# Half-row logits in the attention stages and turnings between expert tiles in the solver stages of a two-layer kernel on one Trainium2 core

## The chip, the core and the metric

The kernel runs on one core of one Trainium2 chip. The metric is device time in microseconds (us): the median of three executions, and beside it one execution that the hardware profiler recorded. Engines are named as the profile names them: PE (TensorE's products) with PEld (its weight loads), DVE (VectorE), ACT (ScalarE), POOL (GpSimd), SP (the engine that issues most DMAs).

## What is computed

Two layers, each an attention part and a mixture of experts, on 8 sequences of 512 rows with 128 features, all in float32. The change lies in the second layer, where both parts run at once. Its attention has 16 heads of 8 features; the softmax is causal, and the probabilities below the diagonal are not applied to the values but make a triangular system that is solved:

```python
logits = jnp.einsum('bhqd,bhkd->bhqk', q, k) * scale
causal_mask = jnp.triu(jnp.full((s, s), -jnp.inf), 1)
probs = jax.nn.softmax(logits + causal_mask, axis=-1)
L = jnp.eye(s) - jnp.tril(probs, -1)
rhs = jnp.diagonal(probs, axis1=-2, axis2=-1)[..., None] * v
A = jax.scipy.linalg.solve_triangular(L, rhs, lower=True)
```

The expert part of that layer sends each row to two of eight experts (128 to 512 features and back, a gelu between), with a capacity of 1280 rows an expert; this makes 40 tiles of 256 rows.

## The kernel before

Nothing is scheduled by a planner: each engine's order is the order of the code in its block, the engines meet at semaphores, and a block ends with a barrier. `solve_attention` walks over the keys in four blocks of 128 (`I` = 0 to 3), each with two stages in turn: `attend(I)` and `solve_block(I)`. One more `attend`, with `I` = -1, runs first.

**attend(I)** makes, for each of 8 sequences (`b`) and 8 slots (`s`, two heads each), the logits of block `I`'s queries against all keys up to there (`exp_logits`), which ACT exponentiates into `Eoff` and `Ed` (L1166, L1168). In the same pass it makes the logits of the next block's queries (`max_logits`), of which DVE takes the row maxima (L1186); these go back through memory as three bfloat16 parts and are three more rows of the next block's products. The float32 factors are split into three bfloat16 parts, so a head takes 48 rows of TensorE, and the two heads of a slot lie one above the other, at partitions 0 and 64. The queries' tiles `Qexp` and `Qmax` have zeros in the other head's rows. So each product uses all 128 rows, with one head's 128 columns at a time. The causal mask is one more product, of the identity with a mask of 128 columns a head (L1095, L1106). `sums` (L1124) multiplies the exponentials with the solved rows in float32, 32 output rows at a time; it comes after the slot's maxima, one pair of slots late. PE may run three jobs of maxima ahead of DVE (banks 4, 5, 7). At the end of each sequence DVE waits for the last sums and copies them to `RT` (L1189). For `I` = 3 there are no maxima.

**solve_block(I)** solves 128 rows for all 128 pairs of sequence and head, in four sub-blocks `c` of 32 rows (`SUB`). DVE goes through the rows (L1423, L1430) and cannot begin a sub-block before POOL has scaled its values (L1331). Before that, PE turns the probabilities of the sub-block in two groups of 16 transposes (`turn_next`, L1208), and ACT scales each of the 32 from its bank (`scale_probs`, L1304). After a sub-block, PE turns the solved rows (`turn_rows`, L1265), ACT copies them (L1319) and PE makes their contribution to the next sub-block (`later_sums`, L1274), which DVE transposes (L1382). Between these, ten expert tiles pass through PE and ACT, `TILES` = (2, 2, 3, 3) of them in the four sub-blocks: `turn` (L745), ACT's copy (L775), `up` (L756), gelu (L782), `down` (L767), copy out (L789); POOL sends the result by two indirect DMAs a tile (L800). POOL's order holds L1331 of sub-block `c` behind the sends of all tiles of sub-block `c-1`. PE's and ACT's order begins a sub-block with its turnings and scalings and then takes the tiles.

## Time and profile before

| | us |
|---|---|
| median of 3 executions (1320.98 to 1325.62) | 1322.7 |
| the profiled execution | 1323.65 |
| its span, first to last instruction | 1321.9 |
| first layer, routing and the projections, to about 484 | 484 |
| attend -1 with the block ahead of it, 484 to 539 | 55 |
| attend 0, 1, 2, 3 | 59, 88, 108, 76 |
| solve_block 0, 1, 2, 3 | 103, 103, 102, 102 |
| last stage, 1280 to 1322 | 42 |

Over the span PE is busy 953 us, DVE 836, ACT 536 and POOL 352. PE's granted clock was 0.824 of 2.4 GHz in the mean; it has two levels, 1.0 (2.4 GHz) and 0.5 (1.2 GHz). The stages are read one by one, since each has its own limit.

### The profile page before, as it was taken

The page shows a single profiled execution, that of the slowest core. Times are in us where ns is not written, and L with a number is a line of the kernel's source. Part 1 is how long each engine was busy: PE and PEld are TensorE (multiplying, and loading weights), DVE is VectorE, ACT ScalarE, POOL GpSimd, SP SyncE. Part 2 cuts the span into 40 slices and gives each one's busy share as a digit, 9 for nine tenths or more (in the row PEclk, how much of TensorE's full clock was granted, in tenths as well). Part 3 has the DMA queues.
Part 4 walks back from the last instruction along what each step waited for, and adds up shares of the span by engine and source line. Part 5 has one row for each costly group of instructions (what it writes and reads, how often), then busy time and mean ns, then how long its engine had stood idle before and what let it go on. Part 6 is the DMA issues. An engine that isn't in the chain of part 4 may idle for free. (4 is left out here: it accounts for less than half of the span.)

```text
span 1321.9 us, 24506 instructions
## 1 busy us (share of the span) xinstructions
PE 953.2 (72%) x8458; PEld 746.2 (56%) x8458; DVE 835.9 (63%) x2663; ACT 536.2 (41%) x1466; POOL 352.4 (27%) x422
## 2 busy tenths in 40 slices
PE   5377399993247406696777987769997887988754
PEld 5256299992232103466665666656666775777643
DVE  6656273221968706586976877967887872038757
ACT  2133144442423300343434535335553346965425
POOL 1177255552006617002150002240001240002240
PEclk9788699997558858796698987789996698988777
DMA  9399388873403885541213421314331313421118
GB/s 213 51 180 269 100 240 237 239 204 96 114 26 85 251 241 145 129 119 34 70 31 85 125 72 30 96 31 119 111 87 41 85 33 101 147 72 38 29 48 228
DMA packets 241803, 153.63 MB, mean 116 GB/s; under 512 B 80432, under 2 KB 226096, under 8 KB 241424
## 3 DMA queue, kind: packets, MB, share of 16 engines
q1 hardware_dynamic: 232528, 133.04, 39.3%
q0 software_dynamic: 9152, 19.02, 4.4%
q8 instruction: 68, 1.11, 0.4%
q14 instruction: 55, 0.45, 0.1%
HBM read 96.76 MB, written 55.24 MB: 115 GB/s over the span
## 5 line engine op out<-in xcount | busy, mean ns | idle before, releaser
L1186 DVE TENSOR_REDUCE mx<-banks 128x1 f32<-128x384 f32 (+3 forms) x352 | 203.2, 634 | 62.3 <-PE banks L1110 61.9
L1166 ACT ACTIVATE Eoff<-banks 128x256 f32<-128x256 f32 (+2 forms) x192 | 114.9, 599 | 86.7 <-PE banks L1095 77.6
L800 POOL DMA_INDIRECT o_dram<-step_o,step_to x80 | 83.5, 1043 | 242.9 <-ACT step_o L789 230.7
L1168 ACT ACTIVATE Ed<-banks 128x256 f32<-128x256 f32 x256 | 97.9, 382 | 110.8 <-PE banks L1095 110.8
L1106 PE MATMUL banks<-masks,identb 128*128 128x128 bf16 (+2 forms) x352 | 90.4, 257 | 58.8 <-DMA Qmax<-q_stack 47.9
L1423 DVE TENSOR_TENSOR prod<-A,Kst_Pn 128x80 f32<-128x80 f32 (+15 forms) x512 | 131.7, 297 | 0.6
L1093 PE MATMUL banks<-Qexp,Kst_Pn 128*128 128x256 bf16 x640 | 115.3, 282 | 19.0 <-DMA Qmax<-q_stack 12.7
L1430 DVE TENSOR_REDUCE A<-prod 128x8 f32<-128x80 f32 (+15 forms) x512 | 125.1, 284 | 0.0
L1110 PE MATMUL banks<-Kst_Pn,Qmax 128*128 128x128 bf16 (+3 forms) x512 | 123.3, 312 | 0.0
L1331 POOL TENSOR_TENSOR A<-A,Kst_Pn 128x256 f32<-128x256 f32 x16 | 15.6, 976 | 377.3 <-DVE Kst_Pn L1370 377.0
L756 PE MATMUL banks<-step_xT,step_w 128*128 128x256 f32 x320 | 98.6, 463 | 20.7 <-issue 15.5
L1304 ACT ACTIVATE Kst_Pn<-banks,rZ 128x32 f32<-128x32 f32 x384 | 69.9, 403 | 96.0 <-DVE rZ L1362 71.0
L596 POOL DMA_INDIRECT o_dram<-e_o,e_to x78 | 77.1, 989 | 92.0 <-DVE e_o L617 79.8
L767 PE MATMUL banks<-step_w,step_h 128*128 128x128 f32 x640 | 83.8, 285 | 20.3 <-ACT step_h L782 20.3
L587 ACT ACTIVATE e_h<-banks,e_b 128x256 f32<-128x256 f32 x156 | 63.2, 471 | 80.5 <-PE banks L557 80.5
L767 PEld LDWEIGHTS banks<-step_w,step_h 128*128 128x128 f32 x640 | 76.1, 195 | 31.8 <-ACT step_h L782 31.8
L756 PEld LDWEIGHTS banks<-step_xT,step_w 128*128 128x128 f32 x320 | 71.0, 234 | 34.3 <-issue 22.9
L1093 PEld LDWEIGHTS banks<-Qexp,Kst_Pn 128*128 128x128 bf16 x640 | 56.1, 100 | 56.1 <-issue 27.1
L1208 PE MATMUL banks<-ident_c,Ed 32*128 32x32 f32 x512 | 78.0, 322 | 11.3 <-PEq L83 11.3
L1208 PEld LDWEIGHTS banks<-ident_c,Ed 32*128 32x128 f32 x512 | 75.8, 254 | 15.2 <-issue 15.0
L1106 PEld LDWEIGHTS banks<-masks,identb 128*128 128x128 bf16 x352 | 35.5, 101 | 80.2 <-DMA Qmax<-q_stack 51.5
L557 PE MATMUL banks<-e_xT,e_w 128*128 128x256 f32 x312 | 76.1, 388 | 5.9 <-DMA e_b<-in_L_ffn_b_dram 4.6
(204 smaller groups left out, 1846.8 us busy)
## 6 DMA issues: line engine op xcount, KB each, us to landing
Kst_Pn<-k_stack SPq DMA_DIRECT2D x32, 512.0 KB, 4.2
rows_dram<-blank SPq DMA_DIRECT2D x12, 858.0 KB, 13.4
e_w<-in_L_w1T_dram SPq DMA_DIRECT2D x39, 256.0 KB, 2.9
e_w<-in_L_w2T_dram SPq DMA_DIRECT2D x39, 256.0 KB, 3.5
Qmax<-q_stack SPq DMA_DIRECT2D x64, 96.0 KB
Qexp<-q_stack SPq DMA_DIRECT2D x64, 96.0 KB
Kst_Pn<-k_stack SPq DMA_DIRECT2D x16, 384.0 KB, 4.0
step_xt<-rows_dram SPq DMA_DIRECT2D x40, 132.0 KB, 2.4
```

The costliest lines, as they stand in the source:

```text
L756: last = self.nc.tensor.matmul(self.up_banks[i][:, (hc % 2) * TS:(hc % 2 + 1) * TS], self.w1[e % 2][:, hc * P:(hc + 1) * P], self.xT[:, :] ...
L767: last = self.nc.tensor.matmul(self.down_bank[:, j * D:(j + 1) * D], self.h[:, hc, j * P:(j + 1) * P], self.w2[e % 2][:, hc, :], start=(hc ...
L800: self.nc.gpsimd.indirect_dma_start(self.o_dram, bass.IndirectOffsetOnAxis(self.to[n][:, j:j + 1], 0), self.o[n][:, j, :], None).then_inc( ...
L1093: last = nc.tensor.matmul(out, Kst[b % 2][:, s, J * P:(J + 1) * P], Qexp[b % 2][:, 2 * s:2 * s + 2, :], start=True, stop=(J < I), skip_gro ...
L1106: nc.tensor.matmul(diagonal, identb[:, :], masks[:, 0:1, :].broadcast_to([P, per_bank, P]), start=True, stop=False, skip_group_check=True)
L1110: last = nc.tensor.matmul(out[:, j * keys_ahead:(j + 1) * keys_ahead], Qmax[b % 2][:, h, :], Kst[b % 2][:, h // 2, 0:keys_ahead], start=Fa ...
L1166: nc.scalar.activation(Eoff[:, n % 4, 0:I, :, :].rearrange("p j h q -> p (j h q)"), big[n % n_big][:, 0:I * 2 * P], ACT.Exp, scale=scale)
L1168: nc.scalar.activation(Ed[:, :, :].rearrange("p (g t) q -> p g t q", g=4)[:, 2 * (n % 2):2 * (n % 2) + 2, n // 2, :], big[n % n_big][:, I ...
L1186: nc.vector.tensor_reduce(out, logits, AX_X, ALU.max, negate=True).then_inc(max_done, 1)
L1208: last = nc.tensor.transpose(out[:, i * SUB:(i + 1) * SUB], Ed[ks, :, g * TURN + i], ident[ks, ks])
L1423: nc.vector.tensor_tensor(prod[:, ds, :, 0:keys], A[:, ds, k0:k0 + keys].rearrange("p d (a k) -> p d a k", a=1).broadcast_to([P, HD // 2, ...
L1430: nc.vector.tensor_reduce(A[:, ds, k0 + keys - 2:k0 + keys], prod[:, ds, :, 0:keys], AX_X, ALU.add).then_inc(row_done, 1)
```

## The change

**attend.** `Qexp` and `Qmax` lose the zeros: they hold 8 slots instead of 16 heads, and each product takes one head's half of the rows, 0 to 50 or 64 to 114 (51 rows, 52 on the diagonal block). The two halves of `exp_logits` are written alternately, to different banks. `max_logits` now makes one job of the slots' first heads and one of their second, each wholly in one half. The mask is made with `spread`, two products of 64 columns a head; the quarter of the diagonal block that these don't reach is masked by a 52nd row, which is in the keys' padding in memory and in the first 64 columns of `Qexp` and `Qmax`. With two jobs a slot, the sums stand between them. The block ahead gets some ten short DVE instructions for this; POOL gets two in attend -1 and one in the first stage.

**solve_block.** A group of turnings and its scalings stands inside each of the first two tiles of a sub-block, between the turning of the next tile and `down`. `TILES` becomes (3, 2, 2, 3). After a sub-block's tiles PE makes 6, 8, 8 or 4 products of 256 float32 columns that nobody reads (`keep_busy`), into the banks that `turn_rows` writes next.

PE in attend 1, one slot with the sums behind it, before (`Qexp`, `Qmax`: queries; `Kst_Pn`: keys; `one`, `Apos`: sums):

```order
L1093 MATMUL banks<-Qexp,Kst_Pn 128x256 x2
L1095 MATMUL banks<-masks,identb 128x256
L1106 MATMUL banks<-masks,identb 128x128
L1110 MATMUL banks<-Kst_Pn,Qmax 128x384
L1106 MATMUL banks<-masks,identb 128x128
L1110 MATMUL banks<-Kst_Pn,Qmax 128x384
L1124 MATMUL banks<-Ed,one 32x128 x4
L1124 MATMUL banks<-Eoff,Apos 32x128 x4
```

And the same slot of the changed kernel:

```order
L1114 MATMUL banks<-Qexp,Kst_Pn 128x128 x4
L1120 MATMUL banks<-masks,spread 128x64 x4
L1134 MATMUL banks<-Kst_Pn,Qmax 128x256
L1137 MATMUL banks<-Kst_Pn,Qmax 128x128
L1143 MATMUL banks<-masks,spread 128x64 x2
L1157 MATMUL banks<-Ed,one 32x128 x4
L1157 MATMUL banks<-Eoff,Apos 32x128 x4
L1134 MATMUL banks<-Kst_Pn,Qmax 128x256
L1137 MATMUL banks<-Kst_Pn,Qmax 128x128
L1143 MATMUL banks<-masks,spread 128x64 x2
```

Three products of 256 columns became eight of 128 and 64, the maxima's columns stay 512 a head, and the sums moved ahead of the second job.

PE in solve_block 0, from its start into sub-block 1, before:

```order
L1208 MATMUL banks<-ident_c,Ed 128x32 x48
L745 MATMUL banks<-ident_c,step_xt 128x128 x2
L756 MATMUL banks<-step_xT,step_w_0 128x256 x4
L745 MATMUL banks<-ident_c,step_xt 128x128 x2
L767 MATMUL banks<-step_w_0,step_h 128x128 x8
L756 MATMUL banks<-step_xT,step_w_0 128x256 x4
L745 MATMUL banks<-ident_c,step_xt 128x128 x2
L767 MATMUL banks<-step_w_0,step_h 128x128 x8
L1265 MATMUL banks<-ident_c,A 32x128 x8
L1274 MATMUL banks<-Ed,own 32x128 x32
L1208 MATMUL banks<-ident_c,Ed 128x32 x32
```

And of the changed kernel, from the second group of turnings to the same `later_sums` (ahead of it stand one group and the first tile's `turn`, `up` and next `turn`):

```order
L1240 MATMUL banks<-ident_c,Ed 128x32 x16
L771 MATMUL banks<-step_w_0,step_h 128x128 x8
L760 MATMUL banks<-step_xT,step_w_0 128x256 x4
L749 MATMUL banks<-ident_c,step_xt 128x128 x2
L1240 MATMUL banks<-ident_c,Ed 128x32 x16
L771 MATMUL banks<-step_w_0,step_h 128x128 x8
L760 MATMUL banks<-step_xT,step_w_0 128x256 x4
L749 MATMUL banks<-ident_c,step_xt 128x128 x2
L771 MATMUL banks<-step_w_0,step_h 128x128 x8
L1296 MATMUL banks<-Ed 128x256 x6
L1302 MATMUL banks<-ident_c,A 32x128 x8
L1311 MATMUL banks<-Ed,own 32x128 x32
```

The 32 turnings ahead of the tiles went between `up` and `down` of two of them, a third tile came in, and the six unread products stand before `turn_rows`.

ACT at the start of solve_block 0, before:

```order
L1304 ACTIVATE Kst_Pn<-banks,rZ 128x32 x32
L775 COPY step_xT<-banks 128x256
L782 ACT_TABLE_LOAD
L782 ACTIVATE step_h<-banks 128x512 x2
L775 COPY step_xT<-banks 128x256
L789 COPY step_o<-banks 128x256
```

And of the changed kernel:

```order
L779 COPY step_xT<-banks 128x256
L786 ACT_TABLE_LOAD
L786 ACTIVATE step_h<-banks 128x512 x2
L779 COPY step_xT<-banks 128x256
L1341 ACTIVATE Kst_Pn<-banks,rZ 128x32 x16
L793 COPY step_o<-banks 128x256
```

The first tile no longer stands behind 32 scalings; its copy out stands behind 16.

The diff, cut to its core:

```diff
-TILES = (2, 2, 3, 3)
+TILES = (3, 2, 2, 3)
+KEEP_BUSY = (6, 8, 8, 4)
...
+HALF = P // 2
+EXP_ROWS = ROWS + 3
+DIAG_ROWS = ROWS + 4
...
                 for J in range(I + 1):
-                    out = big[n % n_big][:, J * 2 * P:(J + 1) * 2 * P]
-                    last = nc.tensor.matmul(out, Kst[b % 2][:, s, J * P:(J + 1) * P], Qexp[b % 2][:, 2 * s:2 * s + 2, :],
-                                            start=True, stop=(J < I), skip_group_check=True)
-                last = nc.tensor.matmul(out, identb[:, :], masks[:, 1:2, :].broadcast_to([P, 2, P]), start=False,
-                                        stop=True, skip_group_check=True)
+                    for hh in range(2):
+                        r = slice(HALF * hh, HALF * hh + (DIAG_ROWS if J == I else EXP_ROWS))
+                        nc.tensor.matmul(big[n % n_big][:, hh * L + J * P:hh * L + (J + 1) * P], Kst[b % 2][r, s, J * P:(J + 1) * P],
+                                         Qexp[b % 2][r, s, :], start=True, stop=(J < I), skip_group_check=True)
+                for a in range(2):
+                    for hh in range(2):
+                        r = slice(HALF * hh, HALF * (hh + 1))
+                        c0 = hh * L + I * P + a * HALF
+                        last = nc.tensor.matmul(big[n % n_big][:, c0:c0 + HALF], spread[r, a, :], masks[r, 1, :], start=False,
+                                                stop=(a == 1), skip_group_check=True)
...
+                w, hh = divmod(n, 2)
...
+                    s = w * per_bank + j
+                    if keys_now:
+                        r = slice(HALF * hh, HALF * hh + EXP_ROWS)
+                        nc.tensor.matmul(out[:, j * keys_ahead:j * keys_ahead + keys_now], Qmax[b % 2][r, s, :],
+                                         Kst[b % 2][r, s, 0:keys_now], start=(j == 0), stop=False, skip_group_check=True)
...
-                    for n in range(n_max * s // NSLOT, n_max * (s + 1) // NSLOT if ahead else 0):
+                    jobs = range(n_max * s // NSLOT, n_max * (s + 1) // NSLOT if ahead else 0)
+                    for n in jobs[:1]:
                         max_logits(b, n)
                     if now and s % 2 == n_big - 2 and (b or s > 1):
                         sums(*divmod(b * LT + s // 2 - 1, LT))
+                    for n in jobs[1:]:
+                        max_logits(b, n)
...
+            def keep_busy(c):
+                pe.wait_ge(row_done, ops * c + 1)
+                for i in range(KEEP_BUSY[c]):
+                    nc.tensor.matmul(wide[:, half * (i % 2):half * (i % 2) + 2 * P], Ed[:, 0, :], Ed[:, 0:2, :].rearrange("p h q -> p (h q)"),
+                                     start=True, stop=True, skip_group_check=True)
...
-                if c + 1 < NSUB:
-                    turn_next(c + 1)
-                for k in tiles[c]:
+                for i, k in enumerate(tiles[c]):
                     if k == tiles[0].start:
                         steps.turn(pe, k)
                     steps.up(pe, k)
                     if k + 1 < tiles[-1].stop:
                         steps.turn(pe, k + 1)
+                    if c + 1 < NSUB and i < per_sub:
+                        turn_next(per_sub * (c + 1) + i)
                     steps.down(pe, k)
+                keep_busy(c)
                 turn_rows(c)
```

## Rows read from the trace of the kernel before

**Rows 1.** Stages: window, us, each engine's busy time (instructions), granted clock, DMA share, GB/s.

```profile
539.00:598.00 59.00, 54.49 (x595) 36.94 (x595) 47.11 (x78) 24.59 (x64) 0.00 (x0) 0.93 0.49 126
598.00:701.00 103.00, 76.80 (x596) 66.19 (x596) 81.22 (x309) 41.83 (x145) 31.32 (x46) 0.77 0.16 42
701.00:789.00 88.00, 80.11 (x979) 51.53 (x979) 68.98 (x142) 43.44 (x129) 0.00 (x0) 0.95 0.37 99
...
892.00:1000.00 108.00, 99.36 (x1299) 65.14 (x1299) 86.04 (x142) 57.09 (x129) 0.00 (x0) 0.96 0.35 98
...
1102.00:1178.00 76.00, 75.22 (x1360) 58.07 (x1360) 5.53 (x8) 67.46 (x129) 0.00 (x0) 0.97 0.42 123
```

**Rows 2.** Groups of DVE instructions in attend 1: busy, mean ns | idle before, releaser.

```profile
L1186 DVE TENSOR_REDUCE mx<-banks 128x1 f32<-128x384 f32 x128 | 62.5, 549 | 14.7 <-PE banks L1110 14.7
L1189 DVE COPY RT<-banks 128x512 f32<-128x512 f32 x8 | 5.5, 692 | 4.6 <-PE banks L1124 4.6
```

**Rows 3.** The same view, DVE in attend 0 and attend 2.

```profile
L1186 DVE TENSOR_REDUCE mx<-banks 128x2 f32<-128x512 f32 x64 | 40.7, 685 | 17.2 <-PE banks L1110 16.8
...
L1186 DVE TENSOR_REDUCE mx<-banks 128x1 f32<-128x512 f32 x128 | 79.6, 682 | 16.1 <-PE banks L1110 16.1
```

**Rows 4.** PE in attend 1 by time: start, length, instruction [idle before].

```profile
705.24 0.31 PE L1106 MATMUL banks<-masks,identb 128*128 128x128 bf16 x1
705.34 0.52 PE L1110 MATMUL banks<-Kst_Pn,Qmax 128*128 128x384 bf16 x1
...
706.22 0.66 PE L1124 MATMUL banks<-Ed,one 128*32 128x128 f32 x8
...
707.23 0.39 PE L1093 MATMUL banks<-Qexp,Kst_Pn 128*128 128x256 bf16 x2
...
709.49 0.39 PE L1093 MATMUL banks<-Qexp,Kst_Pn 128*128 128x256 bf16 x2
...
709.83 0.22 PE L1106 MATMUL banks<-masks,identb 128*128 128x128 bf16 x1
709.89 0.33 PE L1110 MATMUL banks<-Kst_Pn,Qmax 128*128 128x384 bf16 x1
...
711.19 0.43 PE L1124 MATMUL banks<-Ed,one 128*32 128x128 f32 x8
...
711.76 0.39 PE L1093 MATMUL banks<-Qexp,Kst_Pn 128*128 128x256 bf16 x2
```

**Rows 5.** DVE in solve_block 0 by time, its waits at sub-blocks 1 and 3.

```profile
626.45 0.43 DVE L1358 TENSOR_TENSOR A<-A,later_term 128x256 f32<-128x256 f32 x1 [5.90 <-POOL A L1331]
...
677.75 0.43 DVE L1358 TENSOR_TENSOR A<-A,later_term 128x256 f32<-128x256 f32 x1 [7.91 <-POOL A L1331]
```

**Rows 6.** PE in solve_block 0 by time.

```profile
598.70 7.27 PE L1208 MATMUL banks<-ident_c,Ed 32*128 32x32 f32 x48 [4.22 <-PEq L83]
...
675.38 1.95 PE L1274 MATMUL banks<-Ed,own 96*32 96x128 f32 x64 [0.73 <-ACT own L1319]
...
681.84 1.89 PE L756 MATMUL banks<-step_xT,step_w 128*128 128x256 f32 x8
...
686.31 1.89 PE L756 MATMUL banks<-step_xT,step_w 128*128 128x256 f32 x8
```

**Rows 7.** ACT at the start of solve_block 0, and POOL's last steps of sub-block 0.

```profile
605.56 5.82 ACT L1304 ACTIVATE Kst_Pn<-banks,rZ 128x32 f32<-128x32 f32 x32 [14.27 <-DVE rZ L1362]
...
622.57 0.37 ACT L789 COPY step_o<-banks 128x256 f32<-128x256 f32 x1 [1.88 <-PE banks L767]
...
625.48 0.86 POOL L1331 TENSOR_TENSOR A<-A,Kst_Pn 128x256 f32<-128x256 f32 x1
```

**Rows 8.** Three stretches of solve_block 0, as in rows 1.

```profile
599.00:606.00 7.00, 7.00 (x49) 6.88 (x49) 5.84 (x11) 0.44 (x3) 1.84 (x4) 0.50 0.23 58
...
647.00:658.00 11.00, 10.17 (x104) 8.83 (x104) 8.81 (x33) 3.20 (x14) 0.00 (x0) 0.50 0.71 163
663.00:690.00 27.00, 23.71 (x210) 20.74 (x210) 18.89 (x72) 9.96 (x22) 15.58 (x22) 1.00 0.12 33
```

More of the change, by code:

```diff
@@ L1162, in _ @@
                 act.wait_ge(exp_mm, n + 1)
+                logits = big[n % n_big][:, :].rearrange("p (h k) -> p h k", h=2)
                 if I:
@@ L1297, in _, with scale_probs @@
         def _(act):
-            def scale_probs(c):
-                act.wait_ge(rz_ready, c + 1)
-                for g in range(per_sub * c, per_sub * (c + 1)):
-                    act.wait_ge(probs_turned, g)
-                    for i in range(TURN):
-                        q = g * TURN + i
-                        last = nc.scalar.activation(Pn[:, q, :], bank[g % 2][:, i * SUB:(i + 1) * SUB], ACT.Copy, scale=rZ[:, q:q + 1])
-                    last.then_inc(probs_scaled, 1)
+            def scale_probs(g):
+                act.wait_ge(rz_ready, g // per_sub + 1)
+                act.wait_ge(probs_turned, g)
+                for i in range(TURN):
+                    q = g * TURN + i
+                    last = nc.scalar.activation(Pn[:, q, :], bank[g % 2][:, i * SUB:(i + 1) * SUB], ACT.Copy, scale=rZ[:, q:q + 1])
+                last.then_inc(probs_scaled, 1)
             for c in range(NSUB):
-                if c + 1 < NSUB:
-                    scale_probs(c + 1)
-                for k in tiles[c]:
+                for i, k in enumerate(tiles[c]):
                     if k == tiles[0].start:
@@ L1315, in _ @@
                         steps.keep_turned(act, k + 1)
+                    if c + 1 < NSUB and i < per_sub:
+                        scale_probs(per_sub * (c + 1) + i)
                     steps.keep_out(act, k)
@@ L1613, in blank_second @@
                     def blank_second(sp):
-                        sp.wait_ge(pad_set, 1)
+                        sp.wait_ge(pad_set, 2)
                         for b in range(B):
```

100 lines of the change are left out of this document (59 added, 41 removed).

## The prediction

> **What bounds the kernel now.** I read the stages first [rows 1], then DVE's groups by line in the attends [rows 2, 3], PE by time in attend 1 [rows 4], and the waits by time in solve_block 0 [rows 5 to 7]. Until 539 us the change touches only some short fills, so the sum is made in the eight stages from 539 to 1280.
>
> In attends 0 to 2 no engine is alone the bound. PE is busy 80.11 of 88 us in attend 1, DVE 68.98, ACT 43.44 [rows 1]. DVE's time in that stage is 62.5 us of maxima, 5.5 of copies, 14.7 of waiting for the maxima's products and 4.6 of waiting for the last sums of a sequence [rows 2]: 87.3 together. So DVE is always either working or waiting for PE, and a shorter PE shortens the stage until DVE is never idle. In attend 3 there are no maxima; PE is busy 75.22 of 76 us and ACT 67.46 [rows 1], so ACT is next there.
>
> In a solve_block DVE is the chain: 81.22 busy of 103 us, PE 76.80, ACT 41.83 [rows 1]. DVE loses 5.90 us at sub-block 1 and 7.91 at sub-block 3, both times to POOL's scaling L1331 [rows 5], which stands behind the sends of the tiles before it. The chain in sub-block 0 is: 48 turnings on PE from 598.70 to 605.97 [rows 6], 32 scalings on ACT from 605.56 to 611.38, only then the first tile's work on ACT, the copy out of the second tile ending at 622.94, L1331 at 625.48 [rows 7], DVE at 626.45 [rows 5].
>
> **Attends, part by part.** A pair of slots in attend 1, at full clock, takes 2.27 us on PE (709.49 to 711.76), of which the sums are 0.57 (711.19 to 711.76) and each slot 0.85; exponentials' logits and mask are 0.34 of a slot (709.49 to 709.83) and the two heads' maxima the remaining 0.51 [rows 4]. The change does not make the maxima shorter: a head's job has 384 columns and twice 64 of mask before and after, and all of it lies in one half, so the products of a job go through the same rows one after the other; the next job, in the other half, is queued behind it. The exponentials' logits do alternate between halves. If two neighbours run side by side, 0.34 becomes 0.17, and the pair 2 x (0.17 + 0.51) + 0.57 = 1.93.
>
> That tiles run side by side at all is shown for columns: later_sums' 64 records of 128 columns take 1.95 us [rows 6], 0.030 each, where one of 128 columns took 0.06 at the full clock (709.83 to 709.89) [rows 4]. No row shows two halves of rows together. The Trainium skill (TensorEngine Tiling (Array Packing), Theoretical Speedup) gives up to 2x for products of 64 rows or fewer, which would halve the maxima too, a pair of about 1.4 us on PE. The same skill (TensorE: Matmul & The Clock Gate, Part 3) says that products start and end strictly in order, which with jobs wholly in one half leaves the maxima as they are; DVE would bound the stage by either.
>
> DVE needs 68.0 us for 32 pairs, 2.12 a pair [rows 2], more than PE's 1.93. So DVE becomes the bound, and of 2.27 only 0.15 a pair goes, 4.8 us. The 4.6 us at the ends of sequences [rows 2] should go too: the sums now stand ahead of a slot's second job, so they are done one job earlier. That makes 9.4; taken 10, since a little of the first slots' time goes as well; bounds 4.8 (the waits at the sequences' ends stay) and 12.5 (32 pairs and eight such waits are 77.2 of the 88; of the other 10.8, start and end, a quarter goes too). Attend 2 has 86.04 us of DVE in 108 [rows 1], with 79.6 of maxima and 16.1 of waits [rows 3]; by the same half of DVE's 22 idle us, -11 (bounds -5, -15). Attend 0 has one job a slot, so its sums don't move relative to a second one, and its idle time is 59 - 47.11 = 11.9 [rows 1], most of it ahead of the first maximum; taken -3 (0 to -5). Attend 3 falls from PE towards ACT's 67.46: at most -5 within the stage's ends, taken -4. Sum -28.
>
> **The clock in the attends.** Each attend begins at the lower clock (1.2 GHz): at 705.24 a product of 128 columns takes 0.10, at 706.22 the sums take 1.01 instead of 0.57, and at 709.49 it is at the upper one (2.4 GHz) [rows 4]. Being busy is not all that raises it: from 599 to 606 PE was busy 7.00 of 7 us with 32-row turnings, granted clock 0.50; from 647 to 658, with turn_rows, the 64-row products of later_sums and turnings, 10.17 of 11 at 0.50; from 663 to 690, with full-row products, 23.71 of 27 at 1.00 [rows 8]. After the change the attends' logits use 51 rows. I take a somewhat later rise in attends 0 to 2: some 6 us more at the lower clock in each, at about half loss, +8 together (bounds 0 and the rivals below). Attends: -28 + 8 = **-20**. Ten short DVE instructions and three POOL ones ahead of attend -1 and in the first stage: +1 (0 to +3); the first stage's lies beside transfers.
>
> **Solver, per block.** A tile takes 4.47 us of PE at the full clock (681.84 to 686.31), a group of 16 turnings 7.27 / 3 = 2.42 [rows 6], 16 scalings 2.91 [rows 7].
> - Sub-block 1's wait. The first tile starts without 32 turnings (4.85) and 32 scalings (5.82) ahead of it, but both still stand in the first two tiles, and a third tile is ahead of L1331. The groups overlap partly with the tile's other engine. About -5 by the earlier start, +4.5 to +6 by the third tile: taken +1, bounds -2 and +4.5 (the whole tile).
> - Sub-block 2: of DVE's 103 - 81.22 = 21.8 us of idle time [rows 1] the waits at 1 and 3 leave 8.0 for the start, sub-block 2 and the ends; tiles at 2 end no later than before: taken -1, bounds 0 and -2.
> - Sub-block 3's wait is 7.91 [rows 5]. There stand two tiles in sub-block 2 instead of three, 4.47 less, and the groups of turnings, 4.85 on PE and 5.82 on ACT, no longer delay the first tile. Together more than 7.91; -7, bounds -4.5 and -7.9. What is late next is DVE's own rows.
> - Turnings inside tiles put 32-row products between full-row ones; rows 8 show 0.50 where turnings are dense. A lower clock in some tiles: +2, bounds 0 and +5.
> - The unread products cost 1.89 / 4 = 0.47 each [rows 6] (an `up` is four such products), 26 of them 12.3 us a block. PE is idle 103 - 76.80 = 26.2 us a block [rows 1], and they stand where PE waits for DVE's rows. Taken at nothing. Without that cover they delay turn_rows, up to 0.47 to 3.8 us a sub-block.
>
> Sum -5 a block, x 4 = **-20**, bounds -36 (all of the waits at 2 and 3) and +12 (third tile unhidden, nothing gained at 2, tiles at the lower clock).
>
> **Sum.** The profiled execution took 1323.65, 0.95 above the median. 1323.65 - 20 + 1 - 20 = 1284.65; less 0.95, **1284**.
>
> **The rivals.**
> *Attends 0 and 1 stay at the lower clock.* For: the stretch 647 to 658 [rows 8], PE nearly always busy, most of it with products of 64 and 32 rows, and no rise; the attends now consist of such products, and the maxima, the largest part, use one half at a time. Against: the sums still use all 128 rows, and the maxima's columns are many. Price by 0.107 for 128 columns (a column a cycle at 1.2 GHz; 0.10 at 705.24 [rows 4]): attend 1's slot has 384 columns of exponentials' logits a half and 1024 of maxima, 1.17, and 0.57 of sums (half of 1.01 with its switch of 0.13 to the next product): 1.74 x 64 = 111 us, against 80, +31 (88 less some 8 of start and end, here and in the other two). Attend 0: 256 and 768 columns, 0.86, with 0.31 of sums 1.17 x 64 = 75, against 51, +24. With attends 2 and 3 and the solver as forecast: 1323.65 + 55 - 15 + 1 - 20 - 0.95 = **1344**, slower than before.
> *Attend 2 as well.* 512 and 1280 columns, 1.50, and 0.8 of sums: 2.3 x 64 = 148, against 100, +48 instead of -11: **1403**. This mechanism decides the sign once two of the three attends stay down; one alone leaves about 1310.
> *Halves don't run side by side.* Then 0.34 stays 0.34, and only the sums' earlier place helps: at most the 4.6 us in attends 1 and 2, and some of the rest of the waits, -15 with all; no more rise to wait for: **1288**.
> *The solver gains nothing.* Sub-block 1 pays its third tile, +4.5, and the turnings hold the tiles at the lower clock, which uses up sub-block 3's gain: 0 instead of -20: **1304**. For: 599 to 606 at 0.50 while PE was busy throughout [rows 8]. The Trainium skill (TensorE: Matmul & The Clock Gate, Part 4) says that transposes do not count as busy in the same way and the clock does not rise for them; by that rule, with which these 7 us agree, the unread products would be what holds the clock, and only in the waits.
>
> **How the numbers follow.** The forecast's own range is 1252 (attends -36, solver -36) to 1300 (attends -10, solver -14): 0.48. Halves not side by side 1288: 0.10. Solver without gain 1304: 0.12. Attends 0 and 1 at the lower clock 1344: 0.14. Attend 2 too 1403: 0.15. The rest, 0.01, is within 0.3% of before (4 us, about what a measurement of this kernel can tell from no change). Faster 0.48 + 0.10 + 0.12 = 0.70; slower 0.14 + 0.15 = 0.29; same 0.01. Leaving out 1403 and a little at the lower end gives 1252 to 1346.
>
> **What will show it.** Right: in attend 1 a full-clock pair of about 2.1 us with DVE's idle time before the maxima down from 14.7 to under 8 and its wait for sums from 4.6 towards nothing; granted clock of attends 0 to 2 at 0.85 or more; in the blocks the wait at sub-block 3 under 1 us and the one at sub-block 1 between 4 and 10; the stages 701 to 789 and 892 to 1000 about 8 and 9 us shorter. Wrong: a granted clock near 0.5 in any attend (the slower rivals); a logits group at 709.49's place still taking 0.34 at the full clock (no side by side); a wait at sub-block 1 above 10 us, or tiles at 0.50 with no gain at 3 (solver); turn_rows starting late behind unread products.

## The result, and the profile after

The changed kernel takes 1303.15 us in the median of four executions (1300.6 to 1308.23) against 1322.99 before: ratio 0.9854, 95% interval 0.9836 to 0.9871. The forecast was 1284. The profiled execution took 1302.6, its span is 1300.9 against 1321.9. From stage start to stage start, worked out from the first product of each stage in both traces:

| | before | after | difference | forecast |
|---|---|---|---|---|
| start to attend -1 | 497.1 | 500.3 | +3.2 | +1 |
| attend -1 and 0 | 101.6 | 118.0 | +16.4 | about 0 |
| attend 1, 2, 3 | 87.9, 107.4, 76.6 | 76.7, 92.5, 70.3 | -32.5 | -20 |
| solve_block 0, 1, 2 | 103.0, 103.3, 101.8 | 101.9, 101.9, 100.7 | -3.6 | -15 |
| solve_block 3 and the end | 143.1 | 138.7 | -4.5 | -5 |

(The forecast's +8 for the clock is split evenly over attends 0 to 2.) Of the +16.4, attend -1 and its end are 3.2 and attend 0 itself 13.2: its first product comes at 545.97 against 539.56. Stages after, columns as in [rows 1]:

```profile
545.00:618.00 73.00, 69.15 (x1043) 50.26 (x1043) 47.53 (x78) 24.54 (x64) 0.00 (x0) 0.50 0.39 102
618.00:720.00 102.00, 89.89 (x648) 78.31 (x648) 79.06 (x309) 42.15 (x146) 30.00 (x46) 0.83 0.17 43
720.00:797.00 77.00, 68.35 (x1557) 54.75 (x1557) 69.01 (x143) 40.94 (x129) 0.00 (x0) 0.92 0.42 114
...
899.00:991.00 92.00, 83.62 (x1939) 66.00 (x1933) 84.74 (x142) 54.10 (x129) 0.00 (x0) 0.95 0.41 116
...
1092.00:1162.00 70.00, 61.98 (x1808) 51.03 (x1808) 5.53 (x8) 64.29 (x129) 0.00 (x0) 0.94 0.45 134
```

Attend 0 (545 to 618) ran at a granted clock of 0.50 from end to end, where [rows 1] had 0.93. In attends 1 to 3 the clock rose as before. DVE's groups in attend 1 of the changed kernel, as in [rows 2]:

```profile
L1218 DVE TENSOR_REDUCE mx<-banks 128x1 f32<-128x384 f32 x128 | 62.3, 549 | 6.9 <-PE banks L1143 6.8
L1221 DVE COPY RT<-banks 128x512 f32<-128x512 f32 x8 | 5.5, 690 | 1.3 <-PE banks L1157 1.2
```

The waits of 14.7 and 4.6 us are 6.9 and 1.3 now: DVE is the bound (69.01 busy of the 74.0 us from the stage's first to its last instruction). DVE's waits for POOL at sub-blocks 1 and 3 of block 0 and 1 to 3 of block 1, as in [rows 5]:

```profile
646.70 0.42 DVE L1395 TENSOR_TENSOR A<-A,later_term 128x256 f32<-128x256 f32 x1 [6.68 <-POOL A L1368]
697.15 0.43 DVE L1395 TENSOR_TENSOR A<-A,later_term 128x256 f32<-128x256 f32 x1 [9.67 <-POOL A L1368]
827.16 0.43 DVE L1395 TENSOR_TENSOR A<-A,later_term 128x256 f32<-128x256 f32 x1 [8.66 <-POOL A L1368]
850.42 0.42 DVE L1395 TENSOR_TENSOR A<-A,later_term 128x256 f32<-128x256 f32 x1 [3.10 <-POOL A L1368]
875.30 0.42 DVE L1395 TENSOR_TENSOR A<-A,later_term 128x256 f32<-128x256 f32 x1 [4.74 <-POOL A L1368]
```

The wait at sub-block 3 did not go in blocks 0 to 2 (9.67, 4.74, 4.34); only block 3 has none. At sub-block 2, where before only block 2 waited (1.94), blocks 1 to 3 wait 3.10, 3.09 and 3.77 now. Together DVE's waits for POOL in blocks 0 to 2 rose from 15.5 us a block to 17.1.

### The profile page after: what moved, and what is told of

The parts are those of the page before. It is cut to its first block and busy times, and to the rows that moved or that the text cites. A ratio compares the mean times of both kernels' runs of the same rounds, so it can differ in the third digit from the quotient of the medians.

```text
span 1300.9 us, 29238 instructions
## 1 busy us (share of the span) xinstructions
PE 975.2 (75%) x10810; PEld 805.1 (62%) x10810; DVE 832.6 (64%) x2674; ACT 529.3 (41%) x1466; POOL 352.8 (27%) x424
## 5 line engine op out<-in xcount | busy, mean ns | idle before, releaser
L1204 ACT ACTIVATE Ed<-banks 128x256 f32<-128x256 f32 x256 | 111.1, 434 | 127.2 <-PE banks L1120 127.2
L1137 PE MATMUL banks<-Kst_Pn,Qmax 52*128 52x128 bf16 x512 | 106.4, 266 | 46.4 <-DMA Qmax<-q_stack 46.4
L1114 PE MATMUL banks<-Qexp,Kst_Pn 51*128 51x128 bf16 (+1 forms) x1280 | 120.0, 231 | 25.4 <-DMA Qmax<-q_stack 16.7
L1134 PE MATMUL banks<-Kst_Pn,Qmax 51*128 51x128 bf16 (+2 forms) x384 | 107.4, 309 | 9.7 <-DVE mx L1218 9.6
L1368 POOL TENSOR_TENSOR A<-A,Kst_Pn 128x256 f32<-128x256 f32 x16 | 14.7, 918 | 347.7 <-DVE Kst_Pn L1407 347.4
L771 PE MATMUL banks<-step_w,step_h 128*128 128x128 f32 x640 | 99.9, 320 | 8.4 <-ACT step_h L786 8.4
L1143 PE MATMUL banks<-masks,spread 64*128 64x64 bf16 (+2 forms) x704 | 100.6, 234 | 0.0
L771 PEld LDWEIGHTS banks<-step_w,step_h 128*128 128x128 f32 x640 | 91.5, 228 | 13.9 <-ACT step_h L786 12.8
L1114 PEld LDWEIGHTS banks<-Qexp,Kst_Pn 51*128 51x128 bf16 (+1 forms) x1280 | 68.9, 97 | 44.5 <-DMA Qmax<-q_stack 16.9
L1120 PE MATMUL banks<-masks,spread 64*128 64x64 bf16 x1024 | 94.4, 206 | 0.0
L1240 PEld LDWEIGHTS banks<-ident_c,Ed 32*128 32x128 f32 x512 | 76.7, 249 | 16.7 <-issue 16.7
L1137 PEld LDWEIGHTS banks<-Kst_Pn,Qmax 52*128 52x128 bf16 x512 | 52.8, 115 | 54.2 <-DMA Qmax<-q_stack 50.7
```

The source lines that it names most:

```text
L771: last = self.nc.tensor.matmul(self.down_bank[:, j * D:(j + 1) * D], self.h[:, hc, j * P:(j + 1) * P], self.w2[e % 2][:, hc, :], start=(hc ...
L1114: nc.tensor.matmul(big[n % n_big][:, hh * L + J * P:hh * L + (J + 1) * P], Kst[b % 2][r, s, J * P:(J + 1) * P], Qexp[b % 2][r, s, :], star ...
L1134: nc.tensor.matmul(out[:, j * keys_ahead:j * keys_ahead + keys_now], Qmax[b % 2][r, s, :], Kst[b % 2][r, s, 0:keys_now], start=(j == 0), s ...
L1137: nc.tensor.matmul(out[:, j * keys_ahead + keys_now:(j + 1) * keys_ahead], Qmax[b % 2][r, s, :], Kst[b % 2][r, s, keys_now:keys_ahead], st ...
L1143: last = nc.tensor.matmul(heads[:, :, keys_now + a * HALF:keys_now + (a + 1) * HALF], spread[r, a, :], masks[r, 0:1, :].broadcast_to([HALF ...
L1204: nc.scalar.activation(Ed[:, :, :].rearrange("p (g t) q -> p g t q", g=4)[:, 2 * (n % 2):2 * (n % 2) + 2, n // 2, :], logits[:, :, keys_no ...
```

## The experiments

Medians in us, with the ratio to the kernel before on the same chip and its 95% interval.

| | us | ratio |
|---|---|---|
| attends alone | 1314.3 | 0.9937 (0.9912 to 0.9961) |
| solver alone | 1319.7 | 0.9964 (0.9939 to 0.9988) |
| warm0 | 1298.4 | 0.9823 (0.9794 to 0.9852) |
| fill0 | 1344.1 | 1.0158 (1.0120 to 1.0197) |
| sums2 | 1295.2 | 0.9759 (0.9710 to 0.9808) |
| burst0 | 1293.0 | 0.9808 (0.9732 to 0.9883) |
| halves_seq | 1305.4 | 0.9861 (0.9820 to 0.9902) |
| keep0 | 1315.0 | 0.9933 (0.9917 to 0.9950) |
| keep_waits | 1317.7 | 0.9959 (0.9929 to 0.9988) |
| turn_first | 1305.4 | 0.9861 (0.9844 to 0.9879) |
| tiles4 | 1309.7 | 0.9891 (0.9861 to 0.9921) |
| late_loads | 1298.7 | 0.9796 (0.9758 to 0.9835) |
| pool | 1304.5 | 0.9852 (0.9817 to 0.9888) |
| pad_late | 1298.1 | 0.9826 (0.9779 to 0.9873) |
| combo | 1282.6 | 0.9689 (0.9660 to 0.9717) |
| combo_turn | 1284.4 | 0.9713 (0.9697 to 0.9729) |
| combo_loads | 1269.1 | 0.9606 (0.9570 to 0.9642) |

### The two parts apart

The attends alone (att_only; `solve_block` is that of before too):

```diff
-TILES = (3, 2, 2, 3)
+TILES = (2, 2, 3, 3)
...
-                keep_busy(c)
```

> The attends as in the changed kernel, the solver stages and TILES as before. Theory A (the two parts act apart: in the profile of the changed kernel the stages of attend 1 to 3 are 11.2, 14.9 and 6.3 us shorter, attend -1 and 0 together with the block ahead 20 us longer, the four solver blocks 2.0, 1.8, 1.6 and 5.3 shorter): the attends alone give 1323 - 32.4 + 20 = about 1311, with attend 0 at the lower clock throughout (pairs of 2.07 us) and attends 1 to 3 as in the changed kernel. Rival B (the clock in attends 1 to 3 is held by the solver's unread products just ahead of them): one or more of attends 1 to 3 stay at the lower clock, and the time is above 1323.

The solver stages alone (solver_only; the kernel before with `solve_block` of the changed one):

```diff
-TILES = (2, 2, 3, 3)
+TILES = (3, 2, 2, 3)
+KEEP_BUSY = (6, 8, 8, 4)
```

> The solver stages and TILES as in the changed kernel, the attends as before. Theory A (the parts act apart): 1323 - 10.7 = about 1312, blocks of 99 us and the last of 96, attend 0 at the upper clock with pairs of 1.55 us. Rival B (the solver's gain depends on what the attends leave, clock or transfers): blocks of 101 us, and 1320 or more.

The attends alone behave as in the changed kernel: attend 0 at the lower clock, attends 1 to 3 at 74.5, 90.1 and 66.7 us from first to last instruction (74.0, 89.8, 67.8 together). So the solver's unread products don't hold their clock. The solver alone gains 4.7 us, not 11: its blocks take 101.8, 101.6, 101.0 and 96.0 us, against 98.9, 99.5, 98.1 and 95.9 in the changed kernel, though the code is the same. That is as rival B has it; but blocks of 101 to 104 us come behind the changed attends too (in warm0 and pool), so the old attends need not be the cause. The blocks vary by themselves, which is taken up below.

### Attend 0 and the clock

warm0 puts 14 unread full-row products into PE's wait ahead of attend 0:

```diff
+            if I == 0:
+                for i in range(14):
+                    nc.tensor.matmul(bank[6 + i % 2][:, 0:P], ident[:, :], ident[:, :], ...)
             for b in range(B):
```

> The changed kernel with 14 unread float32 products of 128 full rows and 128 columns on PE at the start of attend 0, where PE waits some 7 us for a transfer. Theory A (attend 0 stays at the lower clock only because it begins there, and its half-row products hold the upper clock once it is up, as attends 1 to 3 do from about 7 us after their start): pairs of slots fall from 2.07 us to between 1.44 (DVE's own time) and 1.55, attend 0 is 17 to 20 us shorter, about 1285. Rival B (attend 0's products do not hold the upper clock): granted clock back at 0.50 within some us, gain under 4 us, 1300.

PE in warm0 by time, the sums of some pairs and the first product behind a wait, then two stretches as in [rows 1]:

```profile
562.82 0.43 PE L1157 MATMUL banks<-Ed,one 128*32 128x128 f32 x8
564.05 0.43 PE L1157 MATMUL banks<-Ed,one 128*32 128x128 f32 x8
...
566.42 0.23 PE L1114 MATMUL banks<-Qexp,Kst_Pn 52*128 52x128 bf16 x2 [1.38 <-DMA Qmax<-q_stack]
...
568.73 0.65 PE L1157 MATMUL banks<-Ed,one 128*32 128x128 f32 x8
570.79 0.65 PE L1157 MATMUL banks<-Ed,one 128*32 128x128 f32 x8
```

```profile
541.00:567.00 26.00, 22.62 (x526) 17.03 (x524) 21.21 (x35) 12.46 (x33) 0.00 (x0) 1.00 0.66 166
568.00:603.00 35.00, 34.76 (x508) 25.15 (x505) 24.41 (x43) 11.57 (x31) 0.00 (x0) 0.50 0.34 87
```

Pairs of 1.24 us (most others up to 1.55) at the upper clock, then 2.07: half of each theory. Attend 0's own products, half-row logits with the sums among them, kept the upper clock from 543.28 to 567.5, 24 us. It fell 1.1 us after a wait of 1.38, and with PE busy 34.76 of 35 us it did not come back. That this wait alone lost it is not shown: PE had waited 1.54 us just ahead of 543.28, behind the unread products, and the clock stayed up.

fill0 puts one unread full-row product ahead of each slot's logits in attend 0:

```diff
+                if I == 0:
+                    nc.tensor.matmul(big[n % n_big][:, 2 * P:4 * P], identb[:, :], Kst[b % 2][:, s, 0:2 * P], ...)
                 for J in range(I + 1):
```

> The changed kernel with one unread product of all 128 rows and 256 bfloat16 columns at the head of each slot's logits in attend 0 (64 in all, about 0.21 us each at the lower clock, 0.11 at the upper). With the warm start alone the pairs took 1.24 us from 544.6 until a wait of 1.38 us for a transfer at 566.4, after which the granted clock was 0.50 and the pairs 2.07 to the end of the stage. Theory A (half-row products do not bring the clock up again, full-row ones among them do): the clock rises early in attend 0 and stays, pairs of 1.3 to 1.6 us, attend 0 15 to 20 us shorter, about 1285. Rival B (the clock follows how busy PE is, not the rows in use): it stays at 0.50 and each pair is longer by the two products, 2.2 to 2.5 us, 1307 to 1316.

```profile
569.62 0.39 PE L1112 MATMUL banks<-Kst_Pn,identb 128*128 128x256 bf16 x1
569.94 0.29 PE L1117 MATMUL banks<-Qexp,Kst_Pn 52*128 52x128 bf16 x2
...
570.90 0.65 PE L1160 MATMUL banks<-Ed,one 128*32 128x128 f32 x8
571.49 0.39 PE L1112 MATMUL banks<-Kst_Pn,identb 128*128 128x256 bf16 x1
```

Neither: the clock stays low, as in B, but the pairs are 3.17 us. The 256 columns, 0.21 us at that clock, push the next product back by 0.32 (569.62 to 569.94), so a change from full to half rows costs about 0.11, and slots no longer run into each other. The Trainium skill (TensorEngine Tiling (Array Packing), Key Properties) says that a change of tiling mode drains TensorE; this agrees, at 0.11 us. The test of the full-row products is spoilt by this, so sums2 makes it again without new changes between full and half rows; it makes attend 0's sums twice:

```diff
-                for J in range(I, -1, -1):
+                for J in ([0, 0] if I == 0 else range(I, -1, -1)):
```

> The changed kernel with the sums of attend 0 made twice (eight products of all 128 rows a pair more, 0.50 us at the lower clock; the second overwrites the first), next to the others, so that PE changes between half and full rows no oftener than before. The product among the logits did not show the clock's cause, since each change between full and half rows cost 0.11 us and the overlap of neighbouring slots, pairs of 3.17. Theory A (the share of full-row products decides: in attend 1, where the sums are 1.0 of 2.81 us at the lower clock, it rises after 7 us; in attend 0 they are 0.50 of 2.07): with 1.0 of 2.57 the clock rises, pairs 1.3 to 1.6, attend 0 15 us shorter, about 1288. Rival B (something else in attend 0 keeps it down): pairs of 2.57, attend 0 16 us longer, about 1319.

```profile
541.00:552.00 11.00, 5.87 (x101) 4.65 (x103) 3.18 (x5) 1.92 (x5) 0.00 (x0) 0.51 0.62 156
552.00:602.00 50.00, 48.05 (x1205) 37.89 (x1199) 43.43 (x73) 22.61 (x59) 0.00 (x0) 1.00 0.48 123
```

More full-row work made the stage shorter: the clock rose 6 us after the first product and stayed, most pairs took 1.45 to 1.55, attend -1 and 0 together 102.1 us from first to last instruction against 115.3. So full-row products brought the clock up here, as theory A has it. What in them did it stays open: fill0 had more of them too, in bfloat16 and spread among the logits, and its clock stayed at 0.50. burst0, on warm0, puts six unread products ahead of each later sequence:

```diff
+                        if I == 0 and b:
+                            pe.wait_ge(exp_done, b * NSLOT - n_big + 1)
+                            for i in range(6):
+                                nc.tensor.matmul(big[0][:, 2 * P:3 * P], ident[:, :], ident[:, :], ...)
```

> The warm start of attend 0, with six more unread products of 128 rows and 128 float32 columns at the start of each later sequence of attend 0 (about 0.24 us each at the upper clock, 42 in all), ahead of PE's wait for that sequence's queries. Theory A (the upper clock is lost in a wait of 1.38 us for queries, at 566 us, and half-row products don't bring it back): the products fill that wait, the clock stays up, pairs of 1.24 us through the stage, attend 0 6 to 10 us shorter than with the warm start alone, about 1290. Rival B (the clock falls anyway later in the stage, or the products, 1.4 us a sequence, cost what they bring): within 3 us of 1298.

The clock stays at 1.00 for 58 us, pairs of 1.24 to 1.55 inside a sequence, but 3.03 at each boundary; 102.8 us for the two attends, 2 less than warm0. The products cost most of what they bring. Whether it is the filled waits or the full-row work that held the clock, the run does not separate.

halves_seq makes all products of one head's logits ahead of the other's:

```diff
-                for J in range(I + 1):
-                    for hh in range(2):
+                for hh in range(2):
+                    for J in range(I + 1):
...
```

> The changed kernel with all products of one head's logits ahead of the other's (the halves no longer alternate). Theory A (neighbours in different halves run side by side, which takes 0.17 us off a slot's 0.34): pairs of attend 1 back from 1.96 to about 2.2 us, of attend 3 from 1.96 to about 2.2, attends 1 to 3 longer by 8, 10 and 6 us, about 1325. Rival B (the gain came from the sums' earlier place, and a head's logits overlap with the maxima of the other half behind them anyway): pairs within 0.1 us, 1300 to 1306.

Rival B: the pairs of attends 1, 2 and 3 are 1.96, 2.44 and 1.96 us in both kernels, where DVE or ACT bounds them; at the lower clock, where PE does, the first of attend 1 is 2.81 in both and those of attend 0 are 2.07. The alternation brings nothing. What overlaps is seen in attend 0 of the changed kernel, where L1134 and L1137 are one slot's maxima and L1114 and L1120 the next slot's logits:

```profile
559.33 0.31 PE L1134 MATMUL banks<-Kst_Pn,Qmax 51*128 51x128 bf16 x1
559.34 0.28 PE L1114 MATMUL banks<-Qexp,Kst_Pn 52*128 52x128 bf16 x1
559.44 0.31 PE L1137 MATMUL banks<-Kst_Pn,Qmax 52*128 52x128 bf16 x1
559.45 0.23 PE L1120 MATMUL banks<-masks,spread 64*128 64x64 bf16 x1
...
559.66 0.28 PE L1134 MATMUL banks<-Kst_Pn,Qmax 51*128 51x128 bf16 x1
...
559.76 0.31 PE L1114 MATMUL banks<-Qexp,Kst_Pn 52*128 52x128 bf16 x1
```

Maxima in one half and logits in the other start within 0.01 us of each other. The starts also leave the order of the code: the next slot's L1114 at 559.34 comes ahead of L1137 at 559.44, and that slot's own maxima (559.66) ahead of its second L1114 (559.76). The strict order that the prediction took from the Trainium skill (TensorE: Matmul & The Clock Gate, Part 3) holds here inside each half, not between the halves.

### The solver's blocks

keep0 leaves out the unread products:

```diff
-KEEP_BUSY = (6, 8, 8, 4)
+KEEP_BUSY = (0, 0, 0, 0)
```

> The changed kernel without the unread products in the solver stages. Theory A (they hold the clock over PE's wait for DVE's rows): turn_rows falls back from 1.04 to about 1.97 us and the tiles behind it start at the lower clock, each block 2 to 4 us longer, 1311 to 1319. Rival B (they only fill a wait, and partly delay turn_rows: PE reached it without waiting in sub-blocks 0 to 2 of block 1): 1300 to 1303.

keep_waits leaves out those of sub-blocks 0 and 2:

```diff
-KEEP_BUSY = (6, 8, 8, 4)
+KEEP_BUSY = (0, 8, 0, 4)
```

> The changed kernel with unread products only where PE waits for DVE's rows without them: 0, 8, 0 and 4 in place of 6, 8, 8 and 4 (without any, PE waits 3.9 to 8.6 us ahead of turn_rows in sub-block 1 and 6.8 in sub-block 3, and does not wait in sub-blocks 0 and 2). Theory A (in sub-blocks 0 and 2 they have no cover and stand on the chain to POOL's scaling, 14 x 0.47 = 6.6 us a block, which is where the solver's forecast gain went): blocks 3 to 6 us shorter, 1280 to 1291. Rival B (they carry the upper clock into turn_rows, later_sums and the next tiles, which is worth as much): blocks within 1.5 us, 1298 to 1308.

Without unread products some 12 us are lost (1315.0 against 1303.2). For keep_waits both theories missed, at 1317.7: the products in sub-blocks 0 and 2, with no wait to cover them, are worth as much as all of them. PE's time at the lower clock in the four blocks is 111 us in the changed kernel, 170 in keep0 and 128 in keep_waits, yet the blocks of both are 12 to 13 us longer; so the clock goes the same way, but is not the whole account. Turn_rows and later_sums of sub-block 1 in block 1, of the changed kernel and of keep_waits:

```profile
845.42 3.62 PE L1296 MATMUL banks<-Ed 128*128 128x256 f32 x16
848.88 1.04 PE L1302 MATMUL banks<-ident_c,A 128*64 128x128 f32 x8
```

```profile
846.88 1.92 PE L1302 MATMUL banks<-ident_c,A 128*64 128x128 f32 x8 [3.87 <-DVE A L1467]
849.46 3.64 PE L1311 MATMUL banks<-Ed,own 64*32 64x128 f32 x64 [0.67 <-ACT own L1356]
853.03 1.22 PE L760 MATMUL banks<-step_xT,step_w 128*128 128x256 f32 x2
```

In keep_waits the unread products are there in this sub-block too, but PE then waits 3.87 us, and turn_rows is at the lower clock (in blocks 2 and 3, after 3.12 and 3.15 us, it still takes 1.06). Where the tiles come earlier, the wait they leave is longer than the products that were to fill it.

turn_first (ACT's `scale_probs` likewise), tiles4 and late_loads:

```diff
+                for i in range(per_sub if c + 1 < NSUB else 0):
+                    turn_next(per_sub * (c + 1) + i)
                 for i, k in enumerate(tiles[c]):
...
-                    if c + 1 < NSUB and i < per_sub:
-                        turn_next(per_sub * (c + 1) + i)
```

```diff
-TILES = (3, 2, 2, 3)
-KEEP_BUSY = (6, 8, 8, 4)
+TILES = (2, 2, 2, 4)
+KEEP_BUSY = (6, 8, 8, 0)
```

```diff
-                if next_loads and k == tiles[2].start:
+                if next_loads and k == tiles[3].start:
```

> The changed kernel with both groups of turnings and scalings of a sub-block ahead of its tiles again, as before the change; TILES and the unread products stay. Theory A (their place between tiles is what lets the first tile start early, 5 us in sub-block 0): blocks 3 to 5 us longer, 1315 to 1322. Rival B (PE and ACT have the same work in either order, and the turnings among the tiles take the clock down in them): blocks within 1 us of the changed kernel's, 1300 to 1306.

> The changed kernel with TILES (2, 2, 2, 4) and unread products (6, 8, 8, 0): six tiles ahead of sub-block 3 in place of seven. Theory A (PE's own work ahead of sub-block 3, seven tiles, the turnings and the unread products, is the chain, as it reaches turn_rows without waiting; in sub-block 3 PE has 2.4 us of waiting and 1.9 of unread products, which a tile of 4.47 fills): blocks 3 to 4.5 us shorter, 1285 to 1291. Rival B (the fourth tile ends after DVE's rows, and POOL's sends of it after that): blocks as long as before, 1300 to 1306.

> The changed kernel, with the loads of the next attend (512 KB of keys and the queries) issued by SP three tiles later, behind the rows of the first tile of sub-block 3, in place of the first tile of sub-block 2. Theory A (the rows of sub-block 2's second tile are late since SP queues them behind these loads, which wait for DVE: PE waits 2.51, 3.12 and 1.12 us there in blocks 0 to 2, nothing in block 3): these waits go, sub-block 3 begins earlier in blocks 0 to 2, 2 to 3 us a block and 6 to 8 in all, about 1296. Rival B (the wait is the transfer's own length and moves to another tile): within 2 us of 1303.

turn_first: rival B; the place of the turnings is worth nothing that can be told (98.6, 99.2, 98.2, 98.8 us a block; the last is 2.9 longer, the others as before the edit). tiles4: block 3 is 90.5 us, yet the sends of the fourth tile end later than the solver, and the next attend starts 5.1 us after block 1 in place of 2.5; a loss. late_loads: in block 1 of the changed kernel SP issues the next attend's loads ahead of the tiles' rows, and PE waits for these:

```profile
846.85 0.81 SPq L1019 DMA_DIRECT2D Kst_Pn<-k_stack  x2
...
854.90 1.57 SPq L741 DMA_DIRECT2D step_xt<-rows_dram  x3
```

```profile
857.62 0.69 PE L749 MATMUL banks<-ident_c,step_xt 128*128 128x128 f32 x2 [3.12 <-DMA step_xt<-rows_dram]
```

With the edit these waits are gone, and the median is 4.5 us lower; but its four runs range from 1292.0 to 1307.6, and the profiled one, the longest, still has blocks that differ (94.5, 100.4, 97.8, and 100.8 in block 3, which has no such loads).

Blocks of the same code differ along with PE's clock in them. Over 40 blocks (ten kernels here with the changed solver and no edit to it), from the first to the last instruction of PE and DVE, against the time at the lower clock in the record: 92.2 us with 16.3 at the lower clock, up to 103.8 with 38.8; correlation 0.90, 0.39 us of length a us at the lower clock. The mean is 98.8 with 28.1; the four blocks of before take 99.7 to 101.2 with 46 to 49. This is a correlation: that the clock sets the length is argued, not shown, as a PE that waits longer could lose the clock as well.

### The starts

pool takes a fill of 3.95 us from POOL in attend -1 and gives it to DVE; pad_late holds POOL's new instruction of the first stage until DVE is done (`ready` counts DVE's normalised sequences):

```diff
             @block.gpsimd
...
-                nc.gpsimd.memset(Apos[:, :], 1.0)
...
         @block.vector
+            if I < 0:
+                nc.vector.memset(Apos[:, :], 1.0)
```

```diff
                         pool.wait_ge(pad_set, 1)
+                        pool.wait_ge(ready, B)
                         nc.gpsimd.affine_select(pad[:, :].rearrange(...), ...)
```

> The changed kernel with the fill of the solved rows' array with ones (L1070, 3.95 us on POOL) on DVE in attend -1, where DVE waits 6 us for its first product. Theory A (the sends behind POOL's fills end attend -1: they end at 534.8 against 529.1 before, and the barrier lets attend 0 go some 4 us after): attend 0 starts 4 us earlier, about 1299. Rival B (the maxima's way through memory ends the stage): within 1 us of 1303.

> The changed kernel with POOL's new instruction of the first stage (L1671, 3.82 us at 10.67) held until DVE's last normalised rows, so that it lies in POOL's and DVE's wait of 6.4 us behind them. Theory A (while it runs, DVE's 128x4 addition L140 at 11.11 takes 3.40 us in place of 0.17, and everything behind it starts 2.7 us late, first product at 15.80 against 13.12 before; all kernels here with the new attends show 15.6 to 15.8): first product at about 13.1, every later stage 2.7 us earlier, about 1300. Rival B (the late start is the transfer of the first rows or another cause): first product at 15.6, no gain.

DVE in the first stage of the changed kernel, POOL beside it, and DVE in pad_late:

```profile
11.11 3.40 DVE L140 TENSOR_SCALAR n_rstd<-n_mv 128x4 f32<-128x4 f32 x1
```

```profile
10.67 3.82 POOL L1671 TENSOR_SCALAR_AFFINE_SELECT pad<-pad 16x4096 bf16<-16x4096 bf16 x1
```

```profile
11.11 0.17 DVE L140 TENSOR_SCALAR n_rstd<-n_mv 128x4 f32<-128x4 f32 x1
```

Theory A: the addition that took 3.40 us takes 0.17, the first product comes at 12.56 in place of 15.80. (With the solver blocks' spread, the total, 5 us less, can't tell 2.7.) In pool, attend 0's first product comes 13.2 us after attend -1's last ones, against 17.2 (12.9 before the change); the trace bears A out, the median does not show it: block 1 took 103.8 us there.

### Together

combo has warm0, sums2, pool and pad_late; combo_loads adds late_loads, combo_turn adds turn_first:

> Four edits together on the changed kernel: the warm start of attend 0 (14 unread products in its wait), its sums made twice, the fill L1070 on DVE, and POOL's L1671 late. Theory A (each acts on its own stretch: attend 0 at the upper clock from its first slot, 16 us; attend 0 starting 3.6 earlier against attend -1; 2.7 in the first stage): 1303 - 22 = about 1281, within 5 us, which is the spread that the clock in the solver's tiles makes. Rival B (attend 0 is then bound by its transfers, or the sums made twice cost at the upper clock what they hold): attend 0 no shorter than with the sums alone, 1289 to 1295.

> The four edits of the run before this, and the next attend's loads issued three tiles later. Theory A (the solver blocks' length follows the time that PE spends at the lower clock in them: over 40 blocks of the same code, 92 us with 16 at the lower clock to 104 with 39; PE's waits of 1 to 3 us for rows in sub-block 2 lower it): with the waits gone the blocks 0 to 2 are 1 to 3 us shorter on average, about 1277. Rival B (the order of the tiles' start against the clock's own changes decides, not these waits): 1283, within 3 us, and blocks that still range over 8 us.

> The four edits, with both groups of turnings of a sub-block ahead of its tiles. Theory A (turnings among the tiles break up their full-row products, and whether the clock falls in a tile is then a matter of a few us of timing; ahead of the tiles they cost the same each time): blocks between 98 and 99.5 us in all four, little spread between runs, 1283 to 1286. Rival B (the place has no part in it): blocks range over 8 us as in the changed kernel.

combo is 20 us below the changed kernel; its parts' medians add up to 16.5, of which warm0 and sums2 act on the same attend. combo_turn's blocks take 98.8, 98.8, 98.1 and 97.9 us: with turn_first's, eight blocks within 1.3 us, where the 40 blocks with turnings among the tiles range over 11, so this place does seem to make the length a matter of timing. And the timing can be good: combo_loads is the fastest of all, 53 us below the kernel before. Its blocks, as in [rows 1]:

```profile
594.00:691.00 97.00, 88.26 (x648) 77.26 (x648) 80.21 (x309) 40.16 (x144) 30.11 (x46) 0.86 0.18 45
771.00:865.00 94.00, 83.72 (x648) 73.03 (x648) 80.17 (x309) 39.50 (x144) 30.16 (x46) 0.91 0.23 61
960.00:1052.00 92.00, 83.76 (x648) 73.17 (x648) 78.98 (x309) 40.00 (x144) 30.27 (x46) 0.91 0.21 57
1126.00:1222.00 96.00, 87.28 (x648) 76.19 (x648) 79.05 (x309) 39.89 (x144) 29.92 (x46) 0.88 0.14 39
```

## Why the prediction was wrong

The step that failed is the clock in attend 0; the solver's gain was mis-sized besides. What came is the prediction's own sign of being wrong, a granted clock near 0.5 in an attend. The misses partly cancel: against the forecast, attend -1 and 0 took 16.7 us more, the solver 11.9 more and the start 2.2 more, while attends 1 to 3 took 12.8 less, which is luck as far as the total goes.

- **Attends 1 to 3: right in mechanism, more in size.** DVE became the bound and the waits at the sequences' ends went; -32.5 against -20 with its clock term. A pair of attend 1 takes 1.96 us inside a sequence. The forecast compared 2.12 of DVE with a PE pair of 2.27; but the 2.12 spreads the copies at the sequences' ends over the pairs, and the 2.27 has none of them. The maxima alone are 62.5 us for 32 pairs, 1.95, so 0.3 a pair went and not 0.15. (Two smaller sums are off by their own terms: attend 1's upper bound is 12.1, not 12.5, and attend 2's price in the second rival 147, not 148.)
- **Side by side: right that it happens, wrong in where.** The prediction had only the alternating logits overlap. halves_seq shows that alternation isn't needed, and the rows beside it that the maxima in one half overlap with the logits in the other. So the first rival's prices were too high as well: 2.07 us a pair in attend 0 at the lower clock, where it had 2.34.
- **The clock in attend 0: the step that failed.** The prediction gave attends 0 to 2 a somewhat later rise, +8 in all. Attend 0 never rose: 32 pairs of 2.07 in place of the 1.55 of before are 16.6 us (the attend is 13.2 longer in all). The mechanism stood in its rival (attends of half-row products stay at the lower clock), which the text joined to attend 1 and, for one attend alone, priced at about 1310. sums2 shows that attend 0 lacked full-row work: at the lower clock PE spent 0.59 us of each pair of 2.07 on sums (up to the next product), and the clock stayed down; with the sums made twice it was 1.01 of 2.49, and it rose. In attend 1, which rose, the sums are 1.01 of 2.81. That attend 0 has the fewest sums of the three could be read from the order of the code.
- **The solver: the term that was mis-sized.** -20 was forecast, -8 measured (-5 with the solver alone). The sub-block 3 term of -7 was about -3 in the mean (9.67, 4.74, 4.34 and none, against 7.84), sub-block 1's +1 was +1.9, and sub-block 2's -1 was +2.0, outside its bounds of 0 and -2 (none, 3.10, 3.09, 3.77, against one wait of 1.94). So the path that was to give the gain, DVE's waits for POOL, gave none in blocks 0 to 2. These blocks are 1.6 to 2.0 us shorter all the same: among other things DVE's wait for later_sums, 1.95 in blocks 0 and 1, is 0.53 and none, and the last turn_rows takes 1.09 in place of 1.97. Block 3 is 5.3 shorter. The clock in tiles with turnings was taken at +2 a block with bounds of 0 and +5; the 40 blocks range over 11 us along with it. And the unread products were costed at nothing: right in the sum, for the wrong reason. PE reaches turn_rows without a wait in sub-blocks 0 and 2, so there is no cover; but without the products the kernel is 12 us slower. That they give this back through the clock is in part argued.
- **Loads behind the third sub-block's first tile: not considered.** SP's queue holds the rows of later tiles behind the next attend's loads, which begin at a tile that `TILES` moved; PE waits 1.1 to 3.1 us there. Loads moved back gave 13 us (combo_loads against combo, whose runs do not overlap); the 4.5 of late_loads do not stand clear of its spread.
- **The start: +1 forecast, +6.4 at attend 0's first product.** POOL's step in the first stage does not lie beside transfers: it holds DVE, 2.7 us. POOL's two steps in attend -1, 1.55 us each, delay its sends, which end at 534.8 in place of 529.1, and the end of the sends lets attend 0 go (pool: 3.95 us less on POOL, attend 0 4.0 nearer).

## What to carry to other kernels

Products of half the rows saved PE time here, but attend 0 stayed at the lower clock until full-row products were added to it: price each stage at both clocks, and look first at the stage with the least full-row work and at the waits in it. Work that nobody reads is neither free nor lost; take it away and read the granted clock and the next wait before moving it. An instruction added on an idle POOL can hold a short one on DVE for its whole length, and each queue behind it moves.

## What was not expected of the hardware

More full-row work made a stage shorter by 13 us (sums2). Products that did not raise the clock kept it up for 24 us once it was there; then it fell 1.1 us after a wait of 1.38 and stayed down (warm0), where a wait of 1.54 us earlier had not lowered it. Products in different halves of the rows started out of the code's order. And a 128x4 addition on DVE took 3.40 us beside a POOL instruction of 3.82, where BATCH_NORM_AGGREGATE beside the same instruction kept its 0.38; the Trainium skill (SBUF — State Buffer, SBUF: two separate sides) says that DVE and GpSimd share a pair of ports, which one instruction holds to its end while the other is blocked, for DVE's in a two-port mode or with two inputs in SBUF (the latter only against a GpSimd instruction that reads SBUF). This agrees with it: the addition ended at 14.51, the POOL instruction at 14.49; pad_late removes it. The kernel before shows it too: its first such addition, at 10.28, took 0.39 and ended at 10.67, behind a POOL fill that ended at 10.63.
